# Two scans of a tile become one, with a reset column between them

## The chip, the cores and the metric

The kernel runs on the 8 cores of one Trainium2 chip, one batch element of 1024 tokens on each core; no core talks to another. The metric is the device time of the slowest core in microseconds (us). The engines are called PE (TensorE matmul), DVE (VectorE), ACT (ScalarE), POOL (GpSimd) and SP (SyncE, which issues the transfers). SBUF and PSUM are the two on-chip memories that the engines read and write.

## The reference, cut to what matters

Two layers run one after the other on x (1024 x 128 per core). Each has a state-space mixer and then a mixture of 8 experts, both behind a layer norm with a modulation. Only the mixers' recurrences matter here. Layer 0 has 256 channels and 16 states each:

```
dA = exp(dt_t[..., None] * A)
h  = dA * h + dt_t[..., None] * B_t[:, None, :] * x_t[..., None]
y  = einsum('bds,bs->bd', h, C_t)
```

Layer 1 has 128 channels and 16 states, and sums the states instead of weighting them with C:

```
s = A_t * s + Bx_t ;  output s.sum(-1)
```

So each channel and state is a first-order recurrence over 1024 steps: multiply the running value by `dA`, add `u`.

## The kernel before, in words

**Tiling.** Time is cut into chunks: 4 of 256 tokens for layer 0 (`E0`), and 128, 256, 256, 256, 128 for layer 1 (`E1`). The 128 partitions of a recurrence tile hold 32 channels x 4 groups of states, and the free dimension holds 2 states x the chunk's time steps. A chunk of layer 0 has 16 such tiles (64 in all), a chunk of layer 1 has 8 (40 in all; 16 of them are 128 steps wide).

**One tile of layer 0.** ACT writes `da` = exp(dt * A) for each of the two states (`exp0`, L968). DVE multiplies `dtx_rep` by `b_rep` into `u` (`product`, L1161), in PSUM, 512 columns at once. DVE runs one `tensor_tensor_scan` for each state (`scan0`, L1176): inputs `da` in SBUF and `u` in PSUM, start value `carry0`, output `h`. ACT copies the last column of `h` to `carry0` (L1066) for the same tile of the next chunk. POOL multiplies `h` by `c_rep` into `sums0` (`hc`, L839), both inputs in SBUF. PE adds the states (`sums0`, L1510), and after 16 tiles DVE gates the result (`ygate0`, L1203).

**One tile of layer 1.** POOL makes `u1` (L860), in SBUF, from two SBUF inputs; ACT writes `da` into PSUM, in the space of `b_rep` and `u` (`exp1`, L986); DVE runs two scans (`scan1`, L1192) straight into `sums1`; ACT copies the carry (L1071); PE adds the states (L1523).

**Rings.** `u` has 2 slots, `da0` 6, `da1` 4, `h` 4, `sums0` 8, `sums1` 6, `u1` 3. `u` and `b_rep` take two PSUM banks each, the other 4 are shared by all matmul results (`mm`, the list `BANKS`).

**Order.** Every engine runs a list of tasks in an order written out by hand (`PLANNED`), with semaphores between the engines; an engine stops at the first task whose semaphore isn't there. So DVE's list interleaves products and scans with the routing of the experts (`route`, 17 or 18 small operations for a chunk, L1321 to L1346), `hw` (L1237), residual sums (L1208) and statistics; POOL's list interleaves `hc` and `u1` with small operations of the layer norms (`var_eps` L800, `rstd`, `shift`). PE runs matmuls with no use (`keep_warm`, L1369) ahead of some tasks, as many as `KEEP_WARM` says.

## Time and profile before

| what | value |
|---|---|
| median of the runs (3) | 330.15 us (328.96 to 331.74) |
| profiled execution | 329.82 us |
| its span, slowest core (core 0) | 328.0 us |
| spans of the 8 cores | 321.8 to 328.0 us |
| busy: PE, DVE, ACT, POOL | 273.7, 262.2, 217.3, 170.5 us |

The profiled execution is that of core 0, and every row below is of core 0. Busy time is the union of an engine's instructions. Back-to-back instructions of DVE overlap by some tens of ns, so a mean duration is longer than the time from one start to the next. In the timeline equal neighbours are merged, with their count behind the x.

### The profile page before, as it was taken

What the parts mean: (1) busy time and instruction counts of PE and PEld (TensorE: products, weight loads), DVE (VectorE), ACT (ScalarE), POOL (GpSimd) and SP (SyncE); (2) the same over time, 40 slices, a digit from 0 to 9 for tenths busy, and PEclk for the clock granted to TensorE, in tenths of its full rate; (3) what the DMA queues carried; (4) which work ended last, traced back from release to release, by engine and by line L of the source; (5) the groups of instructions that cost most, each with busy time, mean ns of one, the idle gap of its engine ahead of it and who ended that gap; (6) DMA issues with size and microseconds to landing.
All of it is one profiled execution on the core that took longest, in us unless ns stands there. A gap on an engine that the chain in (4) does not pass through costs nothing. (4 is left out here: it accounts for less than half of the span.)

```text
span 328.0 us, 5225 instructions; the slowest of 8 cores (321.8 to 328.0 us)
## 1 busy us (share of the span) xinstructions
PE 273.7 (83%) x1518; PEld 191.9 (59%) x1518; DVE 262.2 (80%) x648; ACT 217.3 (66%) x449; POOL 170.5 (52%) x228
## 2 busy tenths in 40 slices
...
GB/s 140 300 124 87 203 30 71 85 175 66 173 85 0 6 34 207 86 93 2 1 0 56 141 0 2 0 0 120 77 2 1 50 181 72 16 1 3 0 16 24
DMA packets 20238, 22.40 MB, mean 68 GB/s; under 512 B 2505, under 2 KB 18289, under 8 KB 20082
## 3 DMA queue, kind: packets, MB, share of 16 engines
...
q8 instruction: 12, 0.20, 0.2%
...
## 5 line engine op out<-in xcount | busy, mean ns | idle before, releaser
L839 POOL TENSOR_TENSOR sums<-h,c_rep 128x512 f32<-128x512 f32 x64 | 81.2, 1272 | 63.3 <-DVE h L1176 58.4
L1176 DVE TENSOR_TENSOR_SCAN h<-da,carry,u 128x256 f32<-128x256 f32 x96 | 66.6, 733 | 0.3
L968 ACT ACTIVATE da<-dt_rep,pack_mix 128x256 f32<-128x256 f32 x128 | 56.0, 500 | 1.9 <-DVE h L1176 1.4
L1369 PE MATMUL mm<-ident 128*128 128x128 f32 x320 | 52.3, 320 | 2.6 <-DVE x L1293 2.4
L1369 PEld LDWEIGHTS mm<-ident 128*128 128x128 f32 x320 | 47.8, 229 | 7.4 <-issue 3.5
L1161 DVE TENSOR_TENSOR u<-dtx_rep,b_rep 128x512 f32<-128x512 f32 x64 | 44.1, 692 | 5.7 <-DMA dtx_rep<-dtx 2.4
L878 ACT ACT_TABLE_LOAD x26 | 33.4, 1283 | 0.5
L860 POOL TENSOR_TENSOR u<-dtx_rep,dt_rep 128x512 f32<-128x512 f32 x16 | 20.5, 1286 | 21.4 <-DVE sums L1192 21.4
L1510 PE MATMUL mm<-sums,state_sum 128*32 128x256 f32 x256 | 24.5, 513 | 7.2 <-POOL sums L839 7.2
L1588 PE MATMUL mm<-pack_moe,hw 128*128 128x128 f32 x144 | 24.5, 328 | 4.9 <-DVE hw L1252 3.1
L900 ACT ACTIVATE xn<-x,shift,rstd 128x128 f32<-128x128 f32 x32 | 14.0, 486 | 20.8 <-POOL shift L814 20.8
L1588 PEld LDWEIGHTS mm<-pack_moe,hw 128*128 128x128 f32 x144 | 22.2, 234 | 9.6 <-DVE hw L1237 4.3
L1564 PE MATMUL mm<-hB,pack_moe 128*128 128x256 f32 x80 | 24.7, 440 | 3.6 <-ACT h_act L1016 1.9
L860 POOL TENSOR_TENSOR u<-rep 128x256 f32<-128x256 f32 (+1 forms) x24 | 21.4, 918 | 5.5 <-DVE sums L1192 4.7
L1129 DVE BATCH_NORM_STATS2 stats<-x 128x6 f32<-128x128 f32 x32 | 7.7, 284 | 18.4 <-DMA x<-in_x 18.0
L1293 DVE SCALAR_TENSOR_TENSOR x<-mm,comb,x 128x128 f32<-128x128 f32 x64 | 19.9, 344 | 3.1 <-PE mm L1660 1.9
L1176 DVE TENSOR_TENSOR_SCAN h<-da,u 128x256 f32<-128x256 f32 x32 | 20.2, 672 | 2.1 <-ACT da L968 1.9
L1564 PEld LDWEIGHTS mm<-hB,pack_moe 128*128 128x128 f32 x80 | 15.4, 213 | 8.2 <-ACT h_act L1016 3.0
L1660 PE MATMUL mm<-pack_blk,hB 128*128 128x512 f32 x32 | 18.9, 711 | 1.3 <-DVE x L1293 0.7
L1192 DVE TENSOR_TENSOR_SCAN sums<-b_rep,carry,u 128x256 f32<-128x256 f32 (+1 forms) x32 | 20.0, 666 | 0.0
L1192 DVE TENSOR_TENSOR_SCAN sums<-u,carry 128x256 f32<-128x256 f32 (+1 forms) x32 | 19.7, 663 | 0.0
L1443 PE MATMUL mm<-hA,w_conv 128*128 128x256 f32 x64 | 19.1, 451 | 0.0
(180 smaller groups left out, 499.4 us busy)
## 6 DMA issues: line engine op xcount, KB each, us to landing
...
```

Of the source, the lines that this page charges most:

```text
L839: pool.tensor_tensor(sums0[:, p % SP0, :, 0:n], h[:, p % HP, :, 0:n], v, ALU.mult).then_inc(s_hc, 1)
L860: pool.tensor_tensor(u1[:, q % UP, :, 0:n], b_rows, dtx_k.unsqueeze(1).to_broadcast([P, 2, n]), ALU.mult).then_inc(s_u1, 1)
L878: act.preload_act_table_set("natural_log_exp_and_others")
L968: ins = act.activation(da0[:, p % DP0, i, 0:n], dt_rep[:, c % 2, n * k:n * k + n], ACT.Exp, scale=a0[:, k, s:s + 1])
L1161: dve.tensor_tensor(u[:, p % UB, :, 0:n], dtx_rep[:, c % 2, n * k:n * k + n].unsqueeze(1).to_broadcast([P, 2, n]), b_rep[:, ip, :, 0:n], A ...
L1176: ins = dve.tensor_tensor_scan(h[:, p % HP, i, 0:n], da0[:, p % DP0, i, 0:n], u[:, p % UB, i, 0:n], carry0[:, ring, i:i + 1] if c else 0.0 ...
L1192: ins = dve.tensor_tensor_scan(sums1[:, q % SP1, i, 0:n], da1(q)[:, i, 0:n], u1[:, q % UP, i, 0:n], carry1[:, ring, i:i + 1] if c else 0.0 ...
L1293: ins = dve.scalar_tensor_tensor(out=x[:, i, :], in0=bank_of("expert1", c, hh, i - v.start)[:, D * e:D * e + D], scalar=comb1[:, i, ee:ee ...
L1369: pe.matmul(mm[:, b, 0:P], ident[:], ident[:], start=True, stop=True)
L1510: ins = pe.matmul(v[R * k:R * k + R, CW * m:CW * m + n], state_sum[:], sums0[:, (KPH * b + k) % SP0, i, 0:n], start=False, stop=(ip == IP ...
L1564: ins = pe.matmul(v[:, CW * k:CW * k + n], w1[:, 2 * j + k, :], hB[:, A0[c]:A0[c] + n], start=True, stop=True)
L1588: ins = pe.matmul(acc[:, D * i:D * i + D], src[:, P * i:P * i + P], w2[:, e, :], start=(e == 0 and i == 0), stop=(e == NE), skip_group_che ...
```

## The change

The two states of a tile lie in one run of `2 * SEG` = 514 columns: a head column, 256 steps, a head column, 256 steps. In `da` the head columns hold 0, so the running value restarts there; in `u` they hold the carry. One `tensor_tensor_scan` goes over the whole run. All four rings (`da` 8 slots, `h` 6, `sums` 8, `u` 4) now lie in SBUF and serve both layers. POOL gets 44 new small copies (`uc0`, `uc1`) that put the carries into the heads of `u`, and two memsets for the first ones; ACT's carry copies wait for them. The two PSUM banks of `u` go to `mm` (6 banks). `PLANNED`, `BANKS` and `KEEP_WARM` are written anew for all engines; `KEEP_WARM` adds up to 226 matmuls instead of 160. The loads of `first` and `mix0` swap places. The diff, cut; of the new orders only DVE's products and scans stand here.

```diff
@@ -41,8 +41,9 @@
 EPS = 1e-5
 CW = 256
 BANK = 512
+SEG = CW + 1
 WARM = 12
-MB = 4
+MB = 6
 
 E0 = (256, 256, 256, 256)
 E1 = (128, 256, 256, 256, 128)
@@ -56,11 +57,10 @@
 NP0, NP1 = N0 * PC0, N1 * PH
 CT = CW // P
 
-UB = 2
-DP0, DP1 = 6, 4
-HP = 4
-SP0, SP1 = 8, 6
-UP = 3
+DP = 8
+HP = 6
+SP = 8
+UP = 4
 PARTS = 3
 NSPLIT = 4
 NR0, NR1 = 18, 17
@@ -125,7 +125,8 @@
     each("pe", "spread_b", N0, IP)
     each("dve", "product", NP0)
     each("act", "exp0", NP0, 2)
-    each("dve", "scan0", NP0, 2)
+    each("dve", "scan0", NP0)
+    each("pool", "uc0", (N0 - 1) * PC0 // 2)
     each("act", "carry0", (N0 - 1) * PC0 // 2)
     each("pool", "hc", NP0)
     each("pe", "sums0", NP0 // KPH)
-    each("dve", "scan1", NP1, 2)
+    each("dve", "scan1", NP1)
+    each("pool", "uc1", NP1 // 2)
     each("act", "carry1", (N1 - 1) * PH // 2)
     each("pe", "sums1", NP1 // KPH)
     each("dve", "mix1", N1, 2, 4)
...
+        "product": (13, 14, 15, 16, 18, 20, 22, 24, 26, 28, 30, 32, 34, 36, 38, 41, 46, 47, 48, 49, 53,
+            58, 60, 62, 64, 71, 91, 94, 97, 99, 103, 106, 114, 115, 116, 117, 120, 126, 128, 130, 155,
+            159, 162, 164, 172, 174, 176, 178, 180, 182, 184, 186, 188, 190, 194, 199, 201, 203, 227,
+            234, 240, 245, 247, 249),
+        "scan0": (17, 19, 21, 23, 25, 27, 29, 31, 33, 35, 37, 40, 42, 43, 44, 45, 50, 54, 59, 61, 63,
+            65, 89, 92, 95, 98, 100, 105, 110, 111, 112, 113, 118, 121, 127, 129, 131, 156, 160, 163,
+            168, 173, 175, 177, 179, 181, 183, 185, 187, 189, 193, 198, 200, 202, 204, 228, 230, 231,
+            233, 236, 241, 246, 248, 250),
...
+        "scan1": (251, 252, 253, 254, 256, 257, 258, 259, 260, 269, 270, 271, 273, 302, 317, 318, 320,
+            322, 341, 342, 343, 344, 345, 346, 376, 377, 378, 380, 381, 383, 384, 386, 387, 388, 389,
+            390, 392, 393, 394, 395),
...
-KEEP_WARM = (0, 5, 1, 0, 2, 0, 0, 0, 0, 4, 1, 0, 0, 0, 0, 0, 0, 0, 0, 0, 0, 0, 0, 2, 14, 3, 0, 0, 0, 2, 0, 1, 0,
...
+KEEP_WARM = (1, 9, 2, 0, 0, 1, 1, 0, 0, 3, 1, 0, 0, 0, 0, 0, 0, 11, 13, 0, 0, 0, 0, 3, 7, 0, 0, 0, 0, 0, 1, 0,
...
         carry1 = sb("carry1", [P, PH, 2])
-        da0 = sb("da0", [P, DP0, 2, CW])
-        h = sb("h", [P, HP, 2, CW])
-        sums0 = sb("sums0", [P, SP0, 2, CW])
-        sums1 = sb("sums1", [P, SP1, 2, CW])
-        u1 = sb("u1", [P, UP, 2, CW])
+        da = sb("da", [P, DP, 2 * SEG])
+        h = sb("h", [P, HP, 2 * SEG])
+        sums = sb("sums", [P, SP, 2 * SEG])
+        u = sb("u", [P, UP, 2 * SEG])
...
@@ -474,13 +475,35 @@
         w2 = part("w2").rearrange("p (e d) -> p e d", d=D)
         w_e1 = part("w_e1").rearrange("p (e d) -> p e d", d=D)
 
-        u = ps("u", [P, UB, 2, CW])
         b_rep = ps("b_rep", [P, IP, 2, CW])
         mm = ps("mm", [P, MB, BANK])
 
-        def da1(q):
-
-            return b_rep[:, q % DP1] if q % DP1 < IP else u[:, q % DP1 - IP]
+        def halves_of(tile, slot, n):
+
+            return tile[:, slot, SEG - n - 1:SEG + n + 1].rearrange("p s (i t) -> p s i t", i=2)
+
+        def seg(tile, slots, at, n):
+
+            return halves_of(tile, slice(at % slots, at % slots + 1), n)[:, 0, :, 1:]
+
+        def ends(tile, slots, at, n):
+
+            return halves_of(tile, slice(at % slots, at % slots + 2), n)[:, :, :, n]
+
+        def heads(tile, slots, at):
+
+            return halves_of(tile, slice(at % slots, at % slots + 2), CW)[:, :, :, 0]
+
+        def run_of(tile, slots, at, n):
+
+            return tile[:, at % slots, 0:2 * SEG] if n == CW else tile[:, at % slots, SEG - n:SEG + n + 1]
+
+        def scanned(engine, at):
+
+            if 0 < at <= NP0:
+                engine.wait_ge(s_scan0, at)
+            elif at > NP0:
+                engine.wait_ge(s_scan1, at - NP0)
 
         def by_two(v, width):
             return v.rearrange("p (i t) -> p i t", i=2)[:, :, 0:width]
...
                 pool.memset(sel_b[:], 0.0).then_inc(s_const, 1)
                 pool.memset(carry1[:], 0.0).then_inc(s_const, 1)
+                pool.memset(halves_of(da, slice(0, DP), CW)[:, :, :, 0], 0.0).then_inc(s_const, 1)
+                pool.memset(halves_of(u, slice(0, UP), CW)[:, :, :, 0], 0.0).then_inc(s_const, 1)
                 pool.memset(comb_parts[:], 0.0).then_inc(s_const, 1)
                 pool.memset(pick_row[:], 0.0).then_inc(s_const, 1)
                 for e in range(NE):
                     pool.memset(rev[:, e:e + 1], float(NE - e)).then_inc(s_const, 1)
-                n = N_CONST0 + 6 + NE
+                n = N_CONST0 + 8 + NE
                 pool.wait_ge(s_const, n)
 
...
@@ -829,14 +855,28 @@
                     pool.wait_ge(s_c0[c % 2], done(c))
                 pool.wait_ge(s_scan0, p + 1)
 
-                wait(pool, s_sum0, (p - SP0) // KPH + 1 if p >= SP0 else 0)
+                wait(pool, s_sum0, (p - SP) // KPH + 1 if p >= SP else 0)
                 if p == 0:
 
                     pool.wait_ge(s_mods, 4)
                     pool.wait_ge(s_gates, 4)
                     pool.wait_ge(s_low_pe, 1)
                 v = c_rep[:, c % 2, 0:SHI * n].rearrange("p (i t) -> p i t", i=SHI)[:, 2 * ip:2 * ip + 2, :]
-                pool.tensor_tensor(sums0[:, p % SP0, :, 0:n], h[:, p % HP, :, 0:n], v, ALU.mult).then_inc(s_hc, 1)
+                pool.tensor_tensor(seg(sums, SP, p, n), seg(h, HP, p, n), v, ALU.mult).then_inc(s_hc, 1)
+
+            def uc0(j):
+
+                p = PC0 + 2 * j
+                scanned(pool, p + 2 - UP)
+                pool.wait_ge(s_carry0, j + 1)
+                pool.tensor_copy(heads(u, UP, p), carry0[:, p % PC0:p % PC0 + 2, :]).then_inc(s_uc0, 1)
+
+            def uc1(j):
+
+                q = 2 * j
+                scanned(pool, NP0 + q + 2 - UP)
+                wait(pool, s_carry1, j + 1 - PH // 2)
+                pool.tensor_copy(heads(u, UP, NP0 + q), carry1[:, q % PH:q % PH + 2, :]).then_inc(s_uc1, 1)
 
             def dtx1(c):
                 pool.wait_ge(s_dt1, c + 1)
...
                 b_rows = b_rep1(c).rearrange("p (i t) -> p i t", i=SHI)[:, 2 * ip:2 * ip + 2, :]
                 dtx_k = steps_rep1(c)[:, CW * (KPH + k):CW * (KPH + k) + n]
-                pool.tensor_tensor(u1[:, q % UP, :, 0:n], b_rows, dtx_k.unsqueeze(1).to_broadcast([P, 2, n]),
+                pool.tensor_tensor(seg(u, UP, NP0 + q, n), b_rows, dtx_k.unsqueeze(1).to_broadcast([P, 2, n]),
                                      ALU.mult).then_inc(s_u1, 1)
...
 
-                    wait(act, s_scan0, p - DP0 + 1)
+                    if p < DP:
+                        act.wait_ge(s_const, N_CONST)
+                    scanned(act, p - DP + 1)
                 s = 2 * ip + i
-                ins = act.activation(da0[:, p % DP0, i, 0:n], dt_rep[:, c % 2, n * k:n * k + n], ACT.Exp,
+                ins = act.activation(seg(da, DP, p, n)[:, i], dt_rep[:, c % 2, n * k:n * k + n], ACT.Exp,
                                      scale=a0[:, k, s:s + 1])
                 if i:
...
                 if i == 0:
-                    if q < IP:
-                        act.wait_ge(s_u0, PC0 * (N0 - 1) + H0 * KPH * (q + 1))
-                    elif q < DP1:
-                        act.wait_ge(s_scan0, NP0 - DP1 + q + 1)
-
-                    wait(act, s_scan1, q - DP1 + 1)
+                    scanned(act, NP0 + q - DP + 1)
                 s = 2 * ip + i
-                ins = act.activation(da1(q)[:, i, 0:n], steps_rep1(c)[:, CW * k:CW * k + n], ACT.Exp,
+                ins = act.activation(seg(da, DP, NP0 + q, n)[:, i], steps_rep1(c)[:, CW * k:CW * k + n], ACT.Exp,
                                      scale=a1[:, k, s:s + 1])
...
                 act.wait_ge(s_scan0, p + 2)
-                act.copy(carry0[:, p % PC0:p % PC0 + 2, :], h[:, p % HP:p % HP + 2, :, n - 1]).then_inc(s_carry0, 1)
+                wait(act, s_uc0, j + 1 - PC0 // 2)
+                act.copy(carry0[:, p % PC0:p % PC0 + 2, :], ends(h, HP, p, n)).then_inc(s_carry0, 1)
 
             def carry1_(j):
                 q, n = 2 * j, E1[2 * j // PH]
                 act.wait_ge(s_scan1, q + 2)
-                act.copy(carry1[:, q % PH:q % PH + 2, :], sums1[:, q % SP1:q % SP1 + 2, :, n - 1]
-                                ).then_inc(s_carry1, 1)
+                if j == 0:
+                    act.wait_ge(s_const, N_CONST)
+                wait(act, s_uc1, j + 1)
+                act.copy(carry1[:, q % PH:q % PH + 2, :], ends(sums, SP, NP0 + q, n)).then_inc(s_carry1, 1)
 
             run(act, "act", {"silu_c": silu_c_, "neg_a": neg_a, "low_rank": low_rank, "norm": norm, "hT": hT,
                              "xs0": xs0, "zs0": zs0, 
...
 
-                wait(dve, s_scan0, p - UB + 1)
-                dve.tensor_tensor(u[:, p % UB, :, 0:n],
+                if p == 0:
+                    dve.wait_ge(s_const, N_CONST)
+                scanned(dve, p - UP + 1)
+                dve.tensor_tensor(seg(u, UP, p, n),
                                   dtx_rep[:, c % 2, n * k:n * k + n].unsqueeze(1).to_broadcast([P, 2, n]),
                                   b_rep[:, ip, :, 0:n], ALU.mult).then_inc(s_u0, 1)
 
-            def scan0(p, i):
+            def scan0(p):
+
                 c, n, ring = p // PC0, E0[p // PC0], p % PC0
-                if i == 0:
-                    dve.wait_ge(s_u0, p + 1)
-                    dve.wait_ge(s_da0, p + 1)
-                    if p >= HP:
-
-                        dve.wait_ge(s_hc, p - HP + 1)
-                        dve.wait_ge(s_carry0, min((p - HP) // 2 + 1, (N0 - 1) * PC0 // 2))
-                    if c:
-                        dve.wait_ge(s_carry0, ((c - 1) * PC0 + ring) // 2 + 1)
-                ins = dve.tensor_tensor_scan(h[:, p % HP, i, 0:n], da0[:, p % DP0, i, 0:n], u[:, p % UB, i, 0:n],
-                                             carry0[:, ring, i:i + 1] if c else 0.0, ALU.mult, ALU.add)
-                if i:
-                    ins.then_inc(s_scan0, 1)
-
-            def scan1(q, i):
-                c, n, ring = q // PH, E1[q // PH], q % PH
-                if i == 0:
-                    dve.wait_ge(s_u1, q + 1)
-                    dve.wait_ge(s_da1, q + 1)
-                    if q >= SP1:
-
-                        dve.wait_ge(s_sum1, (q - SP1) // KPH + 1)
-                        dve.wait_ge(s_carry1, min((q - SP1) // 2 + 1, (N1 - 1) * PH // 2))
-                    if c:
-                        dve.wait_ge(s_carry1, ((c - 1) * PH + ring) // 2 + 1)
-                ins = dve.tensor_tensor_scan(sums1[:, q % SP1, i, 0:n], da1(q)[:, i, 0:n], u1[:, q % UP, i, 0:n],
-                                             carry1[:, ring, i:i + 1] if c else 0.0, ALU.mult, ALU.add)
-                if i:
-                    ins.then_inc(s_scan1, 1)
+                dve.wait_ge(s_u0, p + 1)
+                dve.wait_ge(s_da0, p + 1)
+                if c:
+                    dve.wait_ge(s_uc0, ((c - 1) * PC0 + ring) // 2 + 1)
+                if p >= HP:
+
+                    dve.wait_ge(s_hc, p - HP + 1)
+                    dve.wait_ge(s_carry0, min((p - HP) // 2 + 1, (N0 - 1) * PC0 // 2))
+                dve.tensor_tensor_scan(run_of(h, HP, p, n), run_of(da, DP, p, n), run_of(u, UP, p, n), 0.0, ALU.mult, ALU.add
+                                       ).then_inc(s_scan0, 1)
+
+            def scan1(q):
+
+                n = E1[q // PH]
+                dve.wait_ge(s_u1, q + 1)
+                dve.wait_ge(s_da1, q + 1)
+                dve.wait_ge(s_uc1, q // 2 + 1)
+                if q < SP:
+                    dve.wait_ge(s_sum0, (NP0 + q - SP) // KPH + 1)
+                else:
+
+                    dve.wait_ge(s_sum1, (q - SP) // KPH + 1)
+                    dve.wait_ge(s_carry1, min((q - SP) // 2 + 1, (N1 - 1) * PH // 2))
+                dve.tensor_tensor_scan(run_of(sums, SP, NP0 + q, n), run_of(da, DP, NP0 + q, n), run_of(u, UP, NP0 + q, n),
+                                       carry1[:, q % PH, 0:1] if n < CW and q >= PH else 0.0, ALU.mult, ALU.add).then_inc(s_scan1, 1)
 
             def ygate0(c):
                 n = E0[c]
```

In the new order of DVE, 63 gaps lie between the 64 scans of layer 0: 7 hold no task, 30 one product, 2 one `hw0`, 7 a product and one more task of its size (`hw0`, `dt0`, `ygate0`), and 17 hold more, three of these a whole routing. Of the 39 gaps of layer 1, 26 are empty.

## Rows read from the trace of the kernel before

**Rows 1.** Page, busy time by engine: us, share of the span, instructions.
```profile
PE 273.7 (83%) x1518; PEld 191.9 (59%) x1518; DVE 262.2 (80%) x648; ACT 217.3 (66%) x449; POOL 170.5 (52%) x228
```

**Rows 2.** Two stretches: start:end, length, busy us by engine, clock, DMA share, GB/s.
```profile
39.40:215.90 176.50, 153.16 (x840) 107.99 (x838) 157.78 (x317) 136.78 (x269) 97.19 (x98) 0.74 0.25 63
215.90:298.00 82.10, 63.80 (x465) 44.25 (x468) 74.16 (x206) 59.22 (x143) 49.43 (x65) 0.91 0.20 52
```

**Rows 3.** Waits of POOL: line, releaser, us in total, times, longest us.
```profile
POOL sums L839 <- DVE h L1176: 58.4, 42, 6.0
POOL sums L839 <- PE mm L1510: 2.8, 1, 2.8
```

**Rows 4.** Page and groups by form: out<-in, shapes, count, busy us, mean ns, idle.
```profile
L839 POOL TENSOR_TENSOR sums<-h,c_rep 128x512 f32<-128x512 f32 x64 | 81.2, 1272 | 63.3 <-DVE h L1176 58.4
L860 POOL TENSOR_TENSOR u<-dtx_rep,dt_rep 128x512 f32<-128x512 f32 x16 | 20.5, 1286 | 21.4 <-DVE sums L1192 21.4
L1161 DVE TENSOR_TENSOR u<-dtx_rep,b_rep 128x512 f32<-128x512 f32 x64 | 44.1, 692 | 5.7 <-DMA dtx_rep<-dtx 2.4
L1176 DVE TENSOR_TENSOR_SCAN h<-da,u 128x256 f32<-128x256 f32 x32 | 20.2, 672 | 2.1 <-ACT da L968 1.9
L1192 DVE TENSOR_TENSOR_SCAN sums<-u 128x128 f32<-128x128 f32 x8 | 2.9, 406 | 0.2 <-POOL u L860 0.2
L1237 DVE TENSOR_TENSOR hw<-h_act,mm 128x512 f32<-128x512 f32 x16 | 10.6, 679 | 1.9 <-issue 0.8 <-PE mm L1574 0.6 <-ACT h_act L1016 0.2
L968 ACT ACTIVATE da<-dt_rep,pack_mix 128x256 f32<-128x256 f32 x128 | 56.0, 500 | 1.9 <-DVE h L1176 1.4
L986 ACT ACTIVATE u<-dt_rep,pack_mix 128x256 f32<-128x256 f32 x16 | 6.8, 467 | 2.4 <-DVE sums L1192 2.4
L800 POOL TENSOR_SCALAR var_eps<-mean_var 128x2 f32<-128x2 f32 x15 | 3.4, 224 | 15.2 <-DVE mean_var L1136 14.7
L1369 PE MATMUL mm<-ident 128*128 128x128 f32 x320 | 52.3, 320 | 2.6 <-DVE x L1293 2.4
```

**Rows 5.** Timeline, DVE, chunk 0: start us, length us, line, operation, out<-in, count.
```profile
46.69 0.70 DVE L1161 TENSOR_TENSOR u<-dtx_rep,b_rep 128x512 f32<-128x512 f32 x1
47.30 1.26 DVE L1176 TENSOR_TENSOR_SCAN h<-da,u 128x256 f32<-128x256 f32 x2
48.66 0.70 DVE L1161 TENSOR_TENSOR u<-dtx_rep,b_rep 128x512 f32<-128x512 f32 x1
```

**Rows 6.** Timeline, POOL, the same stretch; in brackets idle time before.
```profile
48.63 1.27 POOL L839 TENSOR_TENSOR sums<-h,c_rep 128x512 f32<-128x512 f32 x1 [0.69 <-DVE h L1176]
```

**Rows 7.** Timeline, DVE, layer 0, tile with a carry.
```profile
101.17 1.38 DVE L1176 TENSOR_TENSOR_SCAN h<-da,carry,u 128x256 f32<-128x256 f32 x2
102.58 0.69 DVE L1161 TENSOR_TENSOR u<-dtx_rep,b_rep 128x512 f32<-128x512 f32 x1
```

**Rows 8.** Timeline, DVE, small routing operations.
```profile
85.61 0.17 DVE L1326 TENSOR_TENSOR lgs<-mm,mx 128x16 f32<-128x16 f32 x1
85.81 0.87 DVE L1330 SCALAR_TENSOR_TENSOR pick<-lgs,rev 128x16 f32<-128x16 f32 x1
88.02 0.18 DVE L1335 TENSOR_TENSOR pick<-lgs,mx 128x16 f32<-128x16 f32 x1
267.20 0.17 DVE L1334 TENSOR_REDUCE mx<-lgs 128x2 f32<-128x16 f32 x1
267.40 0.98 DVE L1335 TENSOR_TENSOR pick<-lgs,mx 128x16 f32<-128x16 f32 x1
```

**Rows 9.** Timeline, POOL, what ran beside two of them.
```profile
85.38 1.27 POOL L839 TENSOR_TENSOR sums<-h,c_rep 128x512 f32<-128x512 f32 x1 [0.51 <-DVE h L1176]
267.09 1.26 POOL L860 TENSOR_TENSOR u<-dtx_rep,dt_rep 128x512 f32<-128x512 f32 x1
```

**Rows 10.** Timeline, DVE, scans of 128 columns in layer 1.
```profile
218.27 1.04 DVE L1192 TENSOR_TENSOR_SCAN sums<-b_rep,u 128x128 f32<-128x128 f32 x3
288.97 1.58 DVE L1192 TENSOR_TENSOR_SCAN sums<-b_rep,carry,u 128x128 f32<-128x128 f32 x4
```

142 lines of the change are left out of this document (76 added, 66 removed), and 134 rows, old and new, of tables (KEEP_WARM, PLANNED).

## The prediction

> **What bounds the kernel now.** I read the page's busy times first, then the waits, then the timeline. DVE is busy 262.2 us and PE 273.7 us of a span of 328.0 us [rows 1], but PE's count holds 320 matmuls that nobody reads, 52.3 us [rows 4]. Between the first and the last scan, 39.4 to 298.0 us, DVE works 157.8 of 176.5 us and then 74.2 of 82.1 us [rows 2], and POOL's `hc` waits for it 42 times, 58.4 us in all [rows 3]. So DVE sets the pace there, 26.6 us of idle time apart. One tile shows how: DVE starts a product at 46.69 us, two scans at 47.30 and the next product at 48.66 [rows 5], a period of 1.97 us; POOL's `hc` starts 0.07 us behind the scans (47.30 + 1.26 = 48.56 against 48.63) and runs 1.27 us [rows 6], beside the next product (0.61 us from start to start) and half of the next scan. The reader should keep this overlap in mind: the forecast hangs on it.
>
> **What the merged scan saves by itself.** A scan without a carry takes 672 ns at 256 columns and 406 ns at 128 [rows 4]: 2.08 ns a column. A run of 514 columns is then 672 + 258 x 2.08 = 1.21 us, one of 257 columns 0.67 us. The old pair takes not twice 0.73 but 1.38 us with a carry and 1.26 us without [rows 5, 7], since neighbours overlap. Saved in layer 0: 48 x 0.17 + 16 x 0.05 = 9.0 us. In layer 1: 24 x 0.17 for the wide tiles; for the narrow ones four scans take 1.58 us with a carry and three 1.04 us without [rows 10], so 0.79 and 0.69 us a pair against 0.67: 8 x 0.12 + 8 x 0.02; together 5.2 us. In all 14.2 us of DVE's path. Bounds for the unseen run: it can't be below the two 0.58 us starts that a pair shows (1.26 - 0.68), 1.16 us, nor above the pair itself, 1.38 us.
>
> **What both inputs in SBUF cost.** Before, every scan has one input in PSUM. After, both lie in SBUF, as `hc`'s and `u1`'s inputs on POOL do. No scan of that kind is in the trace, but small DVE operations of that kind are. L1335 reads two SBUF tensors and takes 0.18 us when POOL is idle, but 0.98 us beside a POOL operation; L1330 takes 0.87 us [rows 8]. Their ends are 268.38 and 86.68 us; POOL's `u1` and `hc` beside them end at 268.35 and 86.65 us [rows 9]. Five such stretched operations are in this core's trace, and every one ends with a POOL operation; L1326 and L1334, with at most one SBUF input, run at 0.17 us inside the same two POOL operations [rows 8]. So a DVE instruction with two SBUF inputs waits until a large POOL instruction has ended. What POOL does when a long DVE instruction of that kind runs, no row shows, as none is longer than 0.18 us by itself; bounds: it runs on unhindered, or it waits for the whole scan. I take the second, as one side already waits for the whole of the other's instruction.
>
> The Trainium skill, page "SBUF — State Buffer", section "Who interferes with whom", says that a DVE instruction with two SBUF inputs contends with a GpSimd instruction that reads SBUF, and that whoever comes first keeps the port pair for its whole instruction. By that rule the sum is the one below; the trace agrees for the DVE side, with 0.98 us in place of 0.18.
>
> Layer 0: `hc` cannot run beside a scan, so 0.07 + 1.27 = 1.34 us of it must fit between two scans. The new order has 63 gaps: 7 empty, 32 with one task of 0.61 us, 7 with two such; 17 are longer than 1.34 us. Extra time: 7 x 1.34 + 32 x 0.73 + 7 x 0.12 = 33.6 us. The empty gaps can push their `hc` into a later long gap (`h` has 6 slots): -4. POOL's other work there is 97.2 - 64 x 1.27 = 16 us plus 24 new copies at 0.22 us (`var_eps`, the nearest small operation [rows 4]), 21 us; all, none or part of it meets a scan: 8. DVE's old idle time, 18.7 us, is partly swallowed: between 0 and all, half is 9. Scan saving: -9. Sum for layer 0: 33.6 - 4 + 8 - 9 - 9 = +20.
>
> Layer 1: POOL has 49.4 us plus 20 x 0.22, 53.8 us. It hides under DVE's work that isn't a scan, which is 74.2 - 43.5 = about 31 us (scans: 24 x 1.38, 8 x 0.79 and 8 x 0.69 us, 45 us, less 1.4 us ahead of this stage). That work lies in 13 gaps; the five long ones let POOL run at most 4 tiles ahead (`u` has 4 slots, 1.28 us each), so about 26 us are hidden; 3 us are made before the stage, 4 of the 7.9 idle us are swallowed. 53.8 - 26 - 3 - 4 = 20.8 us of `u1` stand between scans; with the saving of 5.2 us: +15.6.
>
> **The rest.** Products now write SBUF, not PSUM: `hw`, which does so, takes 679 against 692 ns [rows 4], nothing. `da` of layer 1 goes to SBUF, 500 against 467 ns [rows 4]: 48 x 0.03 and as much at most for 32 narrow ones, under 3 us, hidden in ACT's idle time there (59.2 of 82.1 us busy [rows 2]); without that cover it would be 3 us. 66 more idle matmuls at 0.32 us are 21 us of PE; they stand behind waits for banks, so nothing if PE would wait anyway; a single group on the path, 19 of them, would cost 6 us. Two more banks in `mm` and the new order: between 0 and the 2.8 us that `hc` waited for PE [rows 3]; I take -2. The two memsets, the swapped loads and the later first copies lie ahead of the first scan, which waited for DMA: 0, at most 1 either way. ACT's carry copies now wait for POOL's `uc`, and ACT's exponentials stand behind them; `da` has 8 slots, so 0 unless rival three holds.
>
> **Sum.** 20 + 15.6 - 2 = +33.6 us on a span of 328.0: 361.6, plus 1.8 around the span as in the profiled execution (329.82). That execution is 0.3 us below the median of the runs, so 364 us.
>
> **Rivals.**
> 1. Scans don't meet POOL at all (chance 0.16). A scan reads slowly, 2.08 ns a column against `hc`'s 1272 ns for 512 columns, and might leave room; against it, the small operations waited though they read hardly anything. Then 330.15 - 14.2 - 2 = 314 us.
> 2. They exclude each other, but nearly all of POOL's work packs into DVE's other work (0.17). The floor: POOL 97.2 + 49.4 + 9.7 us and scans 88 x 1.21 + 16 x 0.67 = 117.2 us need 273.5 us one after the other, where the stages last 258.6: +14.9, 345 us; 341 to 351. For it: the empty gaps and deeper rings. Against it: `hc` comes right behind its scan, so it cannot wait for a long gap for free. A POOL that runs on beside a scan would land here too.
> 3. No exclusion, but the carry now goes DVE, ACT, POOL, DVE (0.07). Place: layer 1, where `uc1` may only write once the slot's last scan is over, two scans (2.4 us) before its own. It decides once POOL is later than that: one `u1` of 1.28 us and the copy fit, two `u1` and the copy don't (2.8 us). 0.4 us more for 20 pairs and as much in layer 0's 24 take back the 14: about 330 us.
>
> The main case has 0.60. If nothing of the idle time and no `hc` is absorbed and all POOL work meets scans, it is 9 + 4 + 13 + 4 more, 394; with a POOL that runs on beside scans in layer 1, about 350.
>
> **The numbers.** Forecast 364. By itself the main case spans 351 to 390; the range takes in rivals 2 and 3 and leaves out rival 1: 328 to 390. A measurement of this kernel can tell 1% from no change. Faster by over 1% is rival 1, 0.16; within 1% rival 3, 0.07; slower 0.77.
>
> **What would show it.** Right: scans of 514 columns last 1.21 us where POOL is idle and up to 2.5 us behind an `hc`, so their mean is near 1.7 us; each ends about 1.2 us after a POOL operation; some `hc` last over 1.27 us; the chunk 0 period is near 2.6 us instead of 1.97. Wrong: scans at 1.21 us throughout, beside `hc` in the same microsecond (rival 1); DVE waiting by semaphore for POOL's copies (rival 3). The forecast fails too if the single run takes more than 1.38 us alone, or if the new order keeps `hc` and `u1` out of the scans' way.

## The result and the profile after

The changed kernel takes 367.01 us (median, 365.71 to 367.46), the kernel before 330.44 us in the same comparison: a ratio of 1.1102, with the interval 1.1045 to 1.1158. It is 11% slower, 36.4 us. The forecast was 364 us, in a range of 328 to 390. In some executions of every kernel the cores of one die show a lower granted clock and the time is some per cent longer; all ratios in this document leave such executions out.

The page of after, on its slowest core, gives the span and the busy times by engine (us, share of the span, instructions), and below them the groups that matter (line, engine, operation, out<-in, shapes, count | busy us, mean ns of one | idle time before them and what ended it):

```profile
span 363.9 us, 5502 instructions; the slowest of 8 cores (357.5 to 363.9 us)
PE 279.1 (77%) x1650; PEld 203.0 (56%) x1650; DVE 278.5 (77%) x544; ACT 205.0 (56%) x440; POOL 217.5 (60%) x274
...
L1220 DVE TENSOR_TENSOR_SCAN h<-da,u 128x514 f32<-128x514 f32 x64 | 93.3, 1466 | 0.3
L865 POOL TENSOR_TENSOR sums<-h,c_rep 128x512 f32<-128x512 f32 x64 | 86.6, 1361 | 27.3 <-DVE h L1220 24.2
L872 POOL COPY u<-carry 128x4 f32<-128x4 f32 x24 | 12.0, 500 | 14.8 <-DVE h L1220 14.8
```

Beside [rows 1], DVE has 104 instructions fewer and is busy 16.3 us longer; POOL has 46 more and is busy 47 us longer. POOL's new copies are 23.3 us of that (12.0 in L872, 11.3 in L879), the rest is old work that lasts longer: `hc` (L865) has a mean of 1361 against 1272 ns [rows 4]. DVE's scan has a mean of 1466 ns. The shortest scan says what it costs alone (all instances of one line; ns are minimum/median/maximum, then first and last start):

```profile
L1220 DVE TENSOR_TENSOR_SCAN h<-da,u x64: 1198/1356/2953, 40.7 to 221.3; 128x514 f32<-128x514 f32 x64
L865 POOL TENSOR_TENSOR sums<-h,c_rep x64: 1168/1181/2173, 43.8 to 230.7; 128x512 f32<-128x512 f32 x64
L872 POOL COPY u<-carry x24: 183/190/1128, 76.7 to 212.5; 128x4 f32<-128x4 f32 x24
```

The two stages of this core, cut where [rows 2] are: at the first scan, at the end of the last `hc` of layer 0, and at the last scan (start:end, length, busy us of PE, PEld, DVE, ACT and POOL, clock, DMA share, GB/s):

```profile
40.70:232.00 191.30, 145.02 (x952) 108.42 (x953) 167.41 (x250) 132.83 (x278) 129.88 (x130) 0.89 0.23 58
232.00:333.00 101.00, 76.66 (x479) 54.41 (x483) 77.92 (x157) 51.34 (x123) 62.82 (x71) 0.77 0.17 41
```

Against [rows 2], layer 0 is 14.8 us longer and layer 1 18.9 us. Within the longer stages DVE is busy 13.4 us more and idle 20.3 us more (47.0 against 26.7 us). But the two cores aren't alike: [rows 2] have a granted clock of 0.74 in layer 0, these rows 0.89. Two cores with the same 0.86 there, core 4 of before and core 1 of after, cut the same way, give:

```profile
38.85:212.00 173.15, 137.46 (x838) 96.05 (x837) 157.57 (x317) 136.78 (x269) 97.14 (x98) 0.86 0.25 64
212.00:293.80 81.80, 63.13 (x457) 43.52 (x457) 73.92 (x205) 58.94 (x143) 49.59 (x65) 0.92 0.20 52
...
39.90:229.80 189.90, 147.32 (x944) 110.68 (x943) 167.48 (x250) 132.81 (x278) 130.68 (x130) 0.86 0.23 59
229.80:326.40 96.60, 68.27 (x475) 48.64 (x475) 80.10 (x157) 51.33 (x123) 62.38 (x72) 0.86 0.17 43
```

That is 16.8 us more in layer 0 and 14.8 us in layer 1; the medians over all eight cores are 17.8 (173.4 to 191.2) and 14.9 (81.8 to 96.7). The cut matters too: in the new order the first scan of layer 1 starts about 9 us before the last `hc` ends, in the old order 1.4 us.

The timeline of chunk 0, on the slowest core again, shows the mechanism (start us, length us, engine and line; DVE first, then POOL):

```profile
46.17 0.69 DVE L1205 TENSOR_TENSOR u<-dtx_rep,b_rep 128x512 f32<-128x512 f32 x1
46.77 1.63 DVE L1220 TENSOR_TENSOR_SCAN h<-da,u 128x514 f32<-128x514 f32 x1
48.51 0.69 DVE L1205 TENSOR_TENSOR u<-dtx_rep,b_rep 128x512 f32<-128x512 f32 x1
...
69.25 1.22 DVE L1220 TENSOR_TENSOR_SCAN h<-da,u 128x514 f32<-128x514 f32 x1
...
46.14 1.18 POOL L865 TENSOR_TENSOR sums<-h,c_rep 128x512 f32<-128x512 f32 x1 [1.16 <-DVE h L1220]
48.48 1.19 POOL L865 TENSOR_TENSOR sums<-h,c_rep 128x512 f32<-128x512 f32 x1 [1.16 <-DVE h L1220]
...
69.42 2.12 POOL L849 TENSOR_TENSOR dtx<-dt,xs 128x512 f32<-128x512 f32 x1 [0.98 <-DVE dt L1185]
```

The scan issued at 46.77 ends at 48.40, 1.08 us after `hc`'s end (46.14 + 1.18 = 47.32): it did its work only after POOL was done. The other side is in the last two lines: the scan at 69.25 came first and kept its 1.22 us, and POOL's `dtx`, issued at 69.42, lasted 2.12 us (1.27 us in the kernel before) and ended 1.07 us behind the scan's end. A tile now takes 48.51 - 46.17 = 2.34 us in place of 1.97 [rows 5].

### The profile page after: what moved, and what is told of

It is laid out like the page before. It is cut to its first block, busy times and chain, and to the rows that moved or that the text cites. A ratio compares the mean times of both kernels' runs of the same rounds, so it can differ in the third digit from the quotient of the medians.

```text
span 363.9 us, 5502 instructions; the slowest of 8 cores (357.5 to 363.9 us)
## 1 busy us (share of the span) xinstructions
PE 279.1 (77%) x1650; PEld 203.0 (56%) x1650; DVE 278.5 (77%) x544; ACT 205.0 (56%) x440; POOL 217.5 (60%) x274
## 4 chain that ended last, share of the span: by engine, by line
DVE 20%; PE 17%; POOL 13%; issue 10%; ACT 5%; DVEq 0%; POOLq 0%; ACTq 0%
DVE h L1220 5%; POOL u L900 5%; DVE x L1334 4%; POOL sums L865 3%; DVE sums L1235 3%; PE mm L1410 3%; PE mm L1629 2%; PE mm L1701 2%; PE mm L1605 2%; POOL u L879 2%; POOL rstd L835 1%; PE mm L1551 1%; PE mm L1564 1%; ACT L918 1%; PE mm L1693 1%
## 5 line engine op out<-in xcount | busy, mean ns | idle before, releaser
L865 POOL TENSOR_TENSOR sums<-h,c_rep 128x512 f32<-128x512 f32 x64 | 86.6, 1361 | 27.3 <-DVE h L1220 24.2
L1220 DVE TENSOR_TENSOR_SCAN h<-da,u 128x514 f32<-128x514 f32 x64 | 93.3, 1466 | 0.3
L1410 PE MATMUL mm<-ident 128*128 128x128 f32 x452 | 70.9, 313 | 26.9 <-ACT xdbl L979 5.6
L1410 PEld LDWEIGHTS mm<-ident 128*128 128x128 f32 x452 | 63.1, 219 | 39.0 <-DVE x L1249 6.6
L1235 DVE TENSOR_TENSOR_SCAN sums<-da,u 128x514 f32<-128x514 f32 (+1 forms) x32 | 42.4, 1367 | 7.6 <-POOL u L900 6.2
L1564 PE MATMUL mm<-sums,state_sum 128*32 128x256 f32 (+1 forms) x160 | 12.8, 451 | 16.0 <-DVE sums L1235 16.0
L1629 PEld LDWEIGHTS mm<-pack_moe,hw 128*128 128x128 f32 x144 | 18.9, 207 | 8.9 <-DVE hw L1278 7.4
L1551 PE MATMUL mm<-sums,state_sum 128*32 128x256 f32 x256 | 19.0, 416 | 6.2 <-POOL sums L865 6.2
L1471 PE MATMUL mm<-ident,xn 128*128 128x128 f32 x32 | 8.5, 349 | 16.8 <-ACT xn L940 16.7
L1334 DVE SCALAR_TENSOR_TENSOR x<-mm,comb,x 128x128 f32<-128x128 f32 x64 | 19.9, 345 | 2.0 <-PE mm L1701 0.7
L872 POOL COPY u<-carry 128x4 f32<-128x4 f32 x24 | 12.0, 500 | 14.8 <-DVE h L1220 14.8
L879 POOL COPY u<-carry 128x4 f32<-128x4 f32 x20 | 11.3, 567 | 14.0 <-DVE sums L1235 10.6
L1023 ACT ACTIVATE da<-rep,pack_mix 128x128 f32<-128x128 f32 (+1 forms) x48 | 17.3, 427 | 4.0 <-DVE h L1220 3.9
```

What stands on the lines that cost most here:

```text
L865: pool.tensor_tensor(seg(sums, SP, p, n), seg(h, HP, p, n), v, ALU.mult).then_inc(s_hc, 1)
L1220: dve.tensor_tensor_scan(run_of(h, HP, p, n), run_of(da, DP, p, n), run_of(u, UP, p, n), 0.0, ALU.mult, ALU.add).then_inc(s_scan0, 1)
L1235: dve.tensor_tensor_scan(run_of(sums, SP, NP0 + q, n), run_of(da, DP, NP0 + q, n), run_of(u, UP, NP0 + q, n), carry1[:, q % PH, 0:1] if n ...
L1334: ins = dve.scalar_tensor_tensor(out=x[:, i, :], in0=bank_of("expert1", c, hh, i - v.start)[:, D * e:D * e + D], scalar=comb1[:, i, ee:ee ...
L1410: pe.matmul(mm[:, b, 0:P], ident[:], ident[:], start=True, stop=True)
L1551: ins = pe.matmul(v[R * k:R * k + R, CW * m:CW * m + n], state_sum[:], seg(sums, SP, KPH * b + k, n)[:, i], start=False, stop=(ip == IP - ...
```

## The experiments

Ratios are against the kernel before, run on the same chip beside each kernel, and "us" behind a ratio is the ratio's distance from 1 times 330.

**Exclusion without the merged scan, layer 0.** The kernel before, with the product of layer 0 written to idle slots of `sums1` in SBUF instead of PSUM, and the scans still two to a tile.

```diff
-dve.tensor_tensor(u[:, p % UB, :, 0:n],
+dve.tensor_tensor(sums1[:, 4 + p % UB, :, 0:n],
...
-da0[:, p % DP0, i, 0:n], u[:, p % UB, i, 0:n],
+da0[:, p % DP0, i, 0:n], sums1[:, 4 + p % UB, i, 0:n],
```

> The kernel before, its order, banks and two scans a tile unchanged; only layer 0's u lies in SBUF (two idle slots of sums1) instead of PSUM, so each of its 128 scans has two SBUF inputs. Theory (exclusion of such a scan and a POOL operation): the chunk 0 period goes from 1.97 to about 2.4 us, layer 0 grows by 18 to 26 us, in all 348 to 358 us. Rival (the new order, the new banks, the idle matmuls or the carry copies cost the time, not the memory of u): 328 to 333 us.

Ratio 1.0831 (1.0774 to 1.0887), +27.4 us, 355.8 us: as the exclusion has it. Timeline of one tile in chunk 0 (the kernel before with this edit):

```profile
48.67 0.69 DVE L1161 TENSOR_TENSOR sums<-dtx_rep,b_rep 128x512 f32<-128x512 f32 x1
49.27 1.82 DVE L1176 TENSOR_TENSOR_SCAN h<-da,sums 128x256 f32<-128x256 f32 x2
51.17 1.27 POOL L839 TENSOR_TENSOR sums<-h,c_rep 128x512 f32<-128x512 f32 x1 [1.21 <-DVE h L1176]
51.19 0.69 DVE L1161 TENSOR_TENSOR sums<-dtx_rep,b_rep 128x512 f32<-128x512 f32 x1
```

The pair of scans lasts 1.82 us where it lasted 1.26 [rows 5], and the period is 2.52 us. Moving one operand from PSUM to SBUF does that by itself, without the merged scan, the new order or the copies.

**Exclusion without the merged scan, layer 1.** The kernel before with `da` of layer 1 in SBUF (its `u1` lies there anyway).

```diff
 def da1(q):
-    return b_rep[:, q % DP1] if q % DP1 < IP else u[:, q % DP1 - IP]
+    return da0[:, q % DP1]
```

> The kernel before; only layer 1's da lies in SBUF (slots of da0) instead of PSUM, so its 80 scans have two SBUF inputs. Theory (exclusion): u1 on POOL and the scans can no longer overlap, layer 1 grows by 10 to 20 us, 340 to 350 us. Rival (order, banks, copies): 328 to 333 us.

Ratio 1.0602 (1.055 to 1.0654), +19.9 us, 348.2 us: again as the exclusion has it. A scan of 256 columns that takes 734 ns on average before lasts up to 1769 ns here:

```profile
L1190 DVE TENSOR_TENSOR_SCAN sums<-da,carry,u x64: 449/727/1769, 227.4 to 314.4; 128x256 f32<-128x256 f32 x48, 128x128 f32<-128x128 f32 x16
```

**The pair of instructions alone.** A small kernel of its own, the same on every core: eight scans of 514 columns back to back on DVE, each time beside something else on POOL. In short:

```diff
+dve: 8 x tensor_tensor_scan(h, da, second)   # second: u in SBUF, or up in PSUM
+pool: 8 x tensor_tensor(sums, g, c) | 8 x memset(sums) | 16 x tensor_copy(small_out, small_in)
```

> Not the kernel: it copies x to the output and runs scans of 514 columns on DVE and operations on POOL, 8 of each, alone and side by side. Exclusion of two SBUF inputs against POOL's SBUF reads: scans with two SBUF inputs alone 1.21 us, beside POOL's 512-column product up to 2.4 us, the product likewise; scans with one PSUM input 1.21 us beside the same product; scans with two SBUF inputs beside POOL's memset 1.21 us. If any POOL operation excludes such a scan, the memset does as well. If scans with a PSUM input are hindered too: over 1.5 us.

All instances by line, of core 0. L51 and L96 ran alone; L60 ran beside L106, L71 beside L112, L77 beside L118, L83 beside L124:

```profile
L51 DVE TENSOR_TENSOR_SCAN h<-da,u x8: 1201/1203/1229, 7.4 to 15.3; 128x514 f32<-128x514 f32 x8
L96 POOL TENSOR_TENSOR sums<-g,c x8: 1262/1263/1265, 16.6 to 25.1; 128x512 f32<-128x512 f32 x8
L60 DVE TENSOR_TENSOR_SCAN h<-da,u x8: 2219/2219/2337, 36.4 to 51.5; 128x514 f32<-128x514 f32 x8
L106 POOL TENSOR_TENSOR sums<-g,c x8: 1264/2178/2182, 36.4 to 50.4; 128x512 f32<-128x512 f32 x8
L71 DVE TENSOR_TENSOR_SCAN h<-da,up x8: 1199/1200/1225, 62.9 to 70.7; 128x514 f32<-128x514 f32 x8
L112 POOL TENSOR_TENSOR sums<-g,c x8: 1260/1264/1266, 62.9 to 71.5; 128x512 f32<-128x512 f32 x8
L77 DVE TENSOR_TENSOR_SCAN h<-da,u x8: 1201/1202/1229, 72.8 to 80.6; 128x514 f32<-128x514 f32 x8
L118 POOL MEMSET sums<- x8: 524/524/526, 72.9 to 76.1; 128x512 f32 x8
L83 DVE TENSOR_TENSOR_SCAN h<-da,u x8: 1197/1198/1229, 81.9 to 89.8; 128x514 f32<-128x514 f32 x8
L124 POOL COPY small_out<-small_in x16: 181/654/1182, 81.9 to 91.6; 128x4 f32<-128x4 f32 x16
...
36.37 17.33 DVE L60 TENSOR_TENSOR_SCAN h<-da,u 128x514 f32<-128x514 f32 x8 [19.86 <-POOL sums L101]
```

Both sides nearly double (L60, L106), so they take turns. With one scan input in PSUM neither is touched (L71, L112), nor is the scan beside a memset, which only writes (L77, L118). A small copy that lasts 181 ns alone waits for a scan in most cases (L124, median 654 ns), while the scans beside it stay at 1.20 us (L83). Eight turns of both take 17.33 us, 2.17 us a pair, and not 1.20 + 1.26 = 2.46: 0.3 us of a pair, two handovers, run side by side. Part of that isn't peculiar to the pair: alone, scans start 1.13 us apart (7.4 to 15.3 for eight) and products 1.21 us, 2.34 us together.

The Trainium skill, page "SBUF — State Buffer", section "Who interferes with whom", has contention between a DVE instruction with two SBUF inputs and a GpSimd one that reads SBUF, but none with one that only writes. The trace agrees with both halves: 2219 ns beside the product, 1202 ns beside the memset.

**The changed kernel without exclusion.** The scan's second input is a single column of `b_rep` in PSUM, read again for every column; `u` is still made, but isn't used. As `b_rep` is rewritten in each chunk, PE has to wait for the chunk's last scan ahead of `spread_b`.

```diff
-run_of(u, UP, p, n), 0.0, ALU.mult, ALU.add
+b_rep[:, 1, 1, CW - 1:CW].to_broadcast([P, 2 * n + (2 if n == CW else 1)]), 0.0, ALU.mult, ALU.add
...
+if c and ip == 1:
+    pe.wait_ge(s_scan0, PC0 * c)
```

> The kernel after, all of its order, rings, copies and merged scans; each scan reads its second input from one PSUM column, repeated, in place of u (the values are then not the reference's). Theory (exclusion): scans last 1.2 us beside POOL's operations, the 37 us go away and the 14 us of the merged scan appear, 312 to 328 us. Rival (order, banks, copies): 355 us or more.

Ratio 1.0284 (1.0231 to 1.0337), 337.17 us: 27 us are given back, yet it stays slower than before. It met neither expectation: the exclusion is most of the loss, but the kernel without it is far from 314 us. Groups of this kernel:

```profile
L1222 DVE TENSOR_TENSOR_SCAN h<-da,b_rep 128x514 f32<-128x514 f32 x64 | 77.3, 1217 | 2.4 <-ACT da L1010 1.2 <-PE b_rep L1536 1.0
L1536 PE MATMUL b_rep<-xdbl,sel_b 33*128 33x256 f32 x32 | 11.2, 487 | 9.3 <-DVE h L1222 7.8 <-DVE u L1205 1.5
```

The scans are at 1.22 us throughout, so no exclusion is left. The wait that the edit added (`b_rep` for DVE's `h`) holds PE for 7.8 us. The next runs look for what else eats the saving.

**The carry copies.** The changed kernel without POOL's `uc0` and `uc1` and the waits for them; the carried state isn't passed on.

```diff
-pool.tensor_copy(heads(u, UP, p), carry0[:, p % PC0:p % PC0 + 2, :]).then_inc(s_uc0, 1)
-pool.tensor_copy(heads(u, UP, NP0 + q), carry1[:, q % PH:q % PH + 2, :]).then_inc(s_uc1, 1)
```

> The kernel after without POOL's 44 carry copies and the waits for them (heads of u stay 0, so each chunk starts from zero). Exclusion theory: the copies are 44 small POOL operations that also queue for the port, 0.2 to 0.5 us each, partly hidden: 358 to 364 us. Rival (the carry's way over ACT and POOL holds the scans back): below 350 us.

Ratio 1.0994 (1.0951 to 1.1037), 361.0 us: 3.6 us (give or take 2.3) under the changed kernel, as the exclusion has it. The round trip of the carry is no wait of weight.

**The idle matmuls.** The changed kernel without them, and the same with one scan input in PSUM as above.

```diff
-claims = iter(KEEP_WARM or [0] * len(uses))
+claims = iter([0] * len(uses))
```

> The kernel after without the 226 matmuls that KEEP_WARM puts in. In the run with one PSUM input the chain that ended last put 10% of the span on them. If they lie on the path: 5 to 15 us less, 352 to 362 us. If PE would wait anyway, or the lower granted clock takes the gain back: 364 to 372 us.

> The run with one PSUM input for every scan (337.2 us), now without the 226 idle matmuls (values not the reference's). If they are what keeps it above the kernel before: 320 to 330 us. If the new order of the tasks is: 334 to 340 us.

Ratios 1.1092 (1.1016 to 1.1167) and 1.019 (1.0119 to 1.0262). The first is that of the changed kernel; the second overlaps its counterpart's 1.0231 to 1.0337. Without the idle matmuls the cores' mean granted clock is 0.69 to 0.74 in place of 0.81 to 0.85, and the time is the same. That PE at the lower clock uses the room that the idle matmuls took fits this, but wasn't tested by itself. Of the expectations the first run met "364 to 372" (364.9 us), the second "334 to 340" (335.1 us), though the new order turns out not to be the reason.

**The order, the banks.** The changed kernel with the order of work, the four `mm` banks and the idle matmuls of before; each merged scan stands where the second scan of its pair stood. The second run has one scan input in PSUM again, with the added wait, and doesn't use `u`.

```diff
-MB = 6
+MB = 4
...
-PLANNED = {...}      # order of after; BANKS and KEEP_WARM likewise
+PLANNED = {...}      # order of before, copies where their slot is free
```

> The kernel after (merged scans, both inputs in SBUF, shared rings, POOL's carry copies) with the order, the 4 banks and the idle matmuls of the kernel before; a tile's one scan stands where its second scan stood, the copies stand on POOL where they are first free. Exclusion alone: the two runs with one layer's input in SBUF added 26.8 and 19.3 us, the merged scans take back 14: about 361 us. If the new order itself costs time: 345 to 360 us. If the new order was fitted to the exclusion and saves time: 368 us or more.

> As the run before this one, but each scan reads a PSUM column as its second input (values not the reference's), so no exclusion. If the merged scan saves the 14 us that the forecast gave it and the new order is what cost the earlier PSUM run its gain: 314 to 322 us. If the merged scan saves nothing on the path: 328 to 338 us.

Ratios 1.1148 (1.1067 to 1.1229) and 1.0315 (1.0236 to 1.0393). Both agree with their counterparts in the new order (1.1102 and 1.0284); the first, 366.4 us, lies 5 us above what exclusion alone was given and in none of the ranges, the second, 339.6 us, above all that was expected of it. The new order, the two banks and the idle matmuls, taken together, neither help nor hurt beyond the intervals, and the missing gain isn't there.

**One PSUM input, and nothing added.** The old order leaves two PSUM banks free. They are filled once at the start (`still`), and every scan reads its second input there: no wait is added. `u` is still made and not used.

```diff
+still = ps("still", [P, 2 * BANK])
...
-run_of(u, UP, p, n), 0.0, ALU.mult, ALU.add
+still[:, 0:2 * n + (2 if n == CW else 1)], 0.0, ALU.mult, ALU.add
```

> Merged scans in the order and with the banks of the kernel before, as two runs earlier, but the second input of every scan is a run of its own in the two PSUM banks that this order leaves free (values not the reference's), so no wait had to be added on PE as in the two earlier PSUM runs. If that added wait ate the gain of the merged scan: 314 to 320 us. If DVE's 14 us are no longer on the path once they are saved, because chains over PE, ACT and POOL set the pace: 326 to 334 us.

Ratio 1.0056 (1.0017 to 1.0095), 333.1 us, in the range for a saving that isn't on the path. Two differences follow. Against the same kernel with both inputs in SBUF (1.1148), the exclusion costs 0.109, 36 us (33 to 39). Against the run with the added wait (1.0315), that wait cost 8.5 us (give or take 3). And a third reading stands in no term of the forecast: with the exclusion gone, merged scans win nothing as long as the rings are shared. The two stages of its core 4, with about the granted clock of [rows 2] in layer 0 and a lower one in layer 1, cut the same way, and its waits of DVE:

```profile
39.50:211.70 172.20, 149.37 (x838) 105.92 (x837) 143.81 (x250) 136.92 (x273) 94.55 (x123) 0.75 0.25 65
211.70:299.60 87.90, 68.93 (x457) 48.02 (x457) 71.12 (x167) 57.63 (x138) 51.35 (x84) 0.84 0.19 49
...
DVE y L1266 <- PE mm L1573: 7.6, 3, 5.0
DVE y L1328 <- PE mm L1586: 5.5, 3, 2.3
DVE mx L1388 <- PE mm L1608: 4.8, 4, 1.9
```

DVE is busy 214.9 us in the two stages, 17.0 less than before, but idle 45.2 us, 18.5 more. In layer 0 that leaves a stage 4.3 us shorter; layer 1 is 5.8 us longer, though DVE works 3.0 us less in it.

**The copies without exclusion.** The same without `uc0` and `uc1`; nothing is carried on.

```diff
-pool.tensor_copy(heads(u, UP, p), carry0[:, p % PC0:p % PC0 + 2, :]).then_inc(s_uc0, 1)
-pool.tensor_copy(heads(u, UP, NP0 + q), carry1[:, q % PH:q % PH + 2, :]).then_inc(s_uc1, 1)
```

> The run before it without POOL's 44 carry copies and the waits for them (values not the reference's). If the carry's way over POOL costs time by itself, without any exclusion: 4 to 8 us less. If the copies cost only while they queue for the port: the same within 2 us.

Ratio 1.003 (1.0001 to 1.0059), 0.9 us (give or take 1.6) below the run with copies. The copies are no round trip that delays DVE.

**The shared ring.** Before, `u1` has a ring of its own, and its first three tiles are made in the middle of layer 0, at 144.0 us, 70 us ahead of their scans. In the changed kernel, and in all runs on it so far, it shares `u` with layer 0, whose slots are taken until its last scans: there the first tiles stand among the last `hc` (in the runs with the old order they were moved there in POOL's list). Here it has three slots of its own, and its first tiles are back at the old places (one scan input in `still` as above; `da` and `h` are shortened to make room). POOL's first `u1` in the kernel before, then one of the first three in the run with the shared ring (core 2):

```profile
143.99 2.13 POOL L860 TENSOR_TENSOR u<-rep 128x256 f32<-128x256 f32 x3 [0.63 <-DMA rep<-rows]
...
209.01 0.72 POOL L918 TENSOR_TENSOR u<-rep 128x256 f32<-128x256 f32 x1
```

```diff
-DP = 8
-HP = 6
+DP = 6
+HP = 4
...
+u1 = sb("u1", [P, 3, 2 * SEG])
...
-pool.tensor_tensor(seg(u, UP, NP0 + q, n), b_rows, dtx_k.unsqueeze(1).to_broadcast([P, 2, n]),
+pool.tensor_tensor(seg(u1, 3, q, n), b_rows, dtx_k.unsqueeze(1).to_broadcast([P, 2, n]),
```

> The run with the merged scans in the old order and a free PSUM run as second input (333.1 us; values not the reference's), now with a ring of 3 slots of its own for layer 1's u1, made as early as in the kernel before (da has 6 slots and h 4 to make room, as before). In that run layer 1's stage was 6 us longer than before although its scans are shorter. If the shared ring, which lets no u1 be made ahead of layer 0's last scans, is why: 5 to 8 us less, 325 to 328 us. If other chains hold layer 1: 330 to 334 us.

Ratio 0.9867 (0.9805 to 0.9929), 325.6 us by the ratio, from three of its eight executions; the median of all eight is 330.86 us. So the shared ring costs 6.2 us (give or take 2.4, and as much more as the shorter `da` and `h` may cost here), and the merged scan without exclusion and with a ring of its own wins 4.4 us (give or take 2). Scans of core 2, first of layer 0, first and last of layer 1, with the shared ring and then with its own:

```profile
38.98 1.23 DVE L1241 TENSOR_TENSOR_SCAN h<-da,still 128x514 f32<-128x514 f32 x1 [1.88 <-ACT da L1028]
212.35 1.24 DVE L1256 TENSOR_TENSOR_SCAN sums<-da,still 128x257 f32<-128x257 f32 x2
299.66 2.03 DVE L1256 TENSOR_TENSOR_SCAN sums<-da,carry,still 128x257 f32<-128x257 f32 x3
```

```profile
39.35 1.22 DVE L1240 TENSOR_TENSOR_SCAN h<-da,still 128x514 f32<-128x514 f32 x1 [1.94 <-ACT da L1027]
205.30 1.24 DVE L1255 TENSOR_TENSOR_SCAN sums<-da,still 128x257 f32<-128x257 f32 x2
288.42 2.03 DVE L1255 TENSOR_TENSOR_SCAN sums<-da,carry,still 128x257 f32<-128x257 f32 x3
```

From its first to its last scan layer 1 takes 89.3 us with the shared ring and 85.2 us with its own. On all eight cores it is 87.4 to 90.2 us against 83.6 to 85.9 us, so the two don't overlap, whatever the cores' clock. The kernel before has 83.2 us there on the same core (208.27 to 291.49 us), so layer 1 gained nothing even then. All that was won lies in layer 0, 166.0 us against 171.0 on core 2 (mean granted clock 0.85 and 0.87). Where that clock is lower the gain is gone: cores 4 and 5 of this run, at 0.78 and 0.81, take 173.3 and 173.7 us for layer 0, cores 0 and 1 of the kernel before, at 0.79, take 175.1 and 172.2. That speaks for PE as what then holds layer 0, but no run isolates it.

## Why the prediction was right or wrong

The mechanism named as the main case is shown, and the total came out 3 us off. That closeness is luck: the exclusion term was 13 us too high, the merging was given 10 us more than it brings, and the shared ring's 6 us stood in no term.

**The account that the runs give.** Merging by itself, with its carry copies and its operands in SBUF but no exclusion, -4.4 us; the shared ring +6.2; the exclusion, with what queues behind it, +36.0; new order, banks and idle matmuls together -1.5 (1.1102 against 1.1148, inside the intervals). That is +36.3 us; it meets the measured 36.4 by construction, as each part is the difference of neighbouring ratios. The forecast had -14.2 for the merging, +49 for the exclusion (28.6 in layer 0, 20.8 in layer 1, the first three tiles of `u1` already taken off) and -2 for the banks.

**A DVE instruction with two SBUF inputs and a POOL one that reads SBUF exclude each other: right.** It rested on five small routing operations [rows 8, 9]. The first two runs, the small kernel and the one with `still` each show it another way. With two scans to a tile the two layers' exclusions cost 27.4 and 19.9 us, with merged scans 36 us together. The choice between the two bounds for the unseen side (POOL waits for the whole scan) was right as well: `dtx` at 69.42 us, and 2178 ns in the small kernel.

**The price of one meeting: near, its number too high.** The forecast put 1.34 us of `hc` between two scans, so 0.73 us more for a gap with one product, and a period near 2.6 us. The period is 2.34 us, and the same merged scans without exclusion have 1.71 us (below), so a meeting costs 0.63 us. From one `hc` to the next there are 1.18 us of `hc`, 1.08 us of the scan behind it and 0.08 us to the next start; the forecast had 1.27, 1.21 and 0.07. So 0.12 us of the scan runs beside `hc`'s end, and `hc` is shorter. Most of what the period lies below 2.6 is the merged scan, which saves 0.26 us a tile there where 0.05 was counted. Meetings were also fewer: 26 of the 64 scans of layer 0 last under 1.25 us, where the sum had 17 gaps without one. In chunk 0 most scans that meet an `hc` last 1.63 to 1.71 us, near the 1.7 forecast as the mean; over all 64 the mean is 1.47 us. The term that failed is the exclusion's +49, which measured 36. How its 13 us divide between price and number of meetings, and how much waiting swallowed, isn't split up.

**The split over the layers: near, but not for the reasons given.** Layer 0 +20 forecast, +17.8 measured; layer 1 +15.6 forecast, +14.9 measured (medians of the eight cores; the slowest cores alone give 14.8 and 18.9, at unlike clocks). The rest lies ahead of the first scan, +1.2 us, and behind the last, +1.0. The step "3 us are made before the stage" was off: eight tiles of `u1`, 6.6 us, run before the cut, from 215.9 us on, among the last `hc`. Of the 6.2 us that the shared ring costs, no term was in the sum.

**The saving of 14.2 us on DVE's path: the time was there, the path was not.** The scan's duration was right (1.198 to 1.22 us against 1.21), and what DVE needs for a tile fell even more than forecast: with `still`, from scan to next product takes 1.13 us instead of 1.36, as the timeline of chunk 0 shows (shared ring, core 4),

```profile
46.33 1.22 DVE L1241 TENSOR_TENSOR_SCAN h<-da,still 128x514 f32<-128x514 f32 x1
47.46 0.66 DVE L1226 TENSOR_TENSOR u<-dtx_rep,b_rep 128x512 f32<-128x512 f32 x1
48.04 1.22 DVE L1241 TENSOR_TENSOR_SCAN h<-da,still 128x514 f32<-128x514 f32 x1
```

a period of 1.71 us where there were 1.97 [rows 5]. But of the 17 to 18 us by which DVE's busy time fell, 4.4 reached the end at best. The step that failed is "DVE sets the pace there, 26.6 us of idle time apart". Chunk 0 shows how. Its 16 tiles need 4.2 us less of DVE, yet from its first scan to that of chunk 1 it takes 31.4 us in place of 32.1 (core 2, ring of its own). 2.9 us of the rest are one wait, for ACT's `dt` of the next chunk (waits of DVE in that stretch: engine, line and releaser, then us in total, times, longest; before, then with merged scans):

```profile
DVE dt L1143 <- ACT dt L955: 0.4, 1, 0.4
DVE dt L1205 <- ACT dt L1012: 3.3, 1, 3.3
```

ACT is done with `dt` 20.5 us after the first scan in both kernels, so this chain doesn't depend on how fast the scans go, and DVE's list has a task on it. Over all of layer 0 on that core DVE is busy 13.5 us less and the stage is 5.0 us shorter; besides `dt`, the waits for PE (`mx`, `x`, `y`) and for ACT (`hw`, `h_act`) grow. The stage before would have warned of it, by that wait of 0.4 us and by the busy times in the first 36 us of layer 0:

```profile
39.40:75.40 36.00, 33.31 (x143) 19.50 (x145) 32.70 (x52) 31.45 (x69) 24.12 (x19) 0.75 0.37 91
```

PE is busy 33.3 and ACT 31.5 of 36 us, DVE 32.7: three engines within 2 us of each other, and none of the idle matmuls lies in this stretch. Over the whole kernel they don't hold DVE either: the time is the same without them, with the exclusion and with one PSUM input. Rival 1 carried the same mistake: with no exclusion at all it gave 314 us, and the runs that have none give 333 us with the shared ring and 326 us with a ring of its own.

**The small terms.** The idle matmuls, at nothing: right. The new order and the banks, -2: nothing that can be told from zero. The copies: 183 ns alone against 0.22 forecast, but 500 ns on average as they too wait for scans; leaving them out gives back 3.6 us with the exclusion and nothing measurable without.

**The other rivals.** Rival 2, nearly all POOL work packed into gaps (341 to 351), didn't happen: the time is 16 us above its upper end, and the scans' mean is 1466 ns where packing would leave most of them at 1.2 us (26 of 64 are). Rival 3, the carry's round trip, is refuted by the run without copies and without exclusion, where leaving them out won 0.9 us (give or take 1.6) and not 14.

**What stays open.** Why `hc` mostly lasts 1.17 to 1.19 us in the changed kernel and in every run with its tiles of 514 columns, but 1.27 in the kernel before and 1.26 in the small kernel, wasn't settled. The ring was tested on the old order and without exclusion only; that it costs as much in the changed kernel is taken over from there. The kernels with a scan input in PSUM and those without copies don't compute the reference's values. A kernel that keeps a true `u` in PSUM with merged scans wasn't tried: two slots of 514 columns are 1028, and its two banks hold 1024. No run that computes the whole reference beats the kernel before.
